# A new static instruction order for the four local-attention and MLP jobs of a fused transformer kernel

**Profiler page.** How to read it: one execution, slowest core, us unless ns; L and a number is a source line. 1 busy time by engine, 2 the same in 40 slices (tenths; PEclk the granted TensorE clock), 3 DMA queues, 4 the chain that set the end, 5 groups by cost and what they waited for, 6 DMA issues and landing times. The chain is left out here.

```text
span 204.3 us, 4030 instructions; the slowest of 8 cores (201.2 to 204.3 us)
## 1 busy us (share of the span) xinstructions
PE 173.9 (85%) x1568; PEld 121.7 (60%) x1568; DVE 136.8 (67%) x311; ACT 115.4 (56%) x216; POOL 44.5 (22%) x52
## 2 busy tenths in 40 slices
PE   8779707689999998999588987899779997799894
PEld 7539704255555456848355756666567566668782
DVE  6699207999984121478748987669885998866332
ACT  2374309457388782454426657855659665686161
POOL 4001850007400000029100660005800067000000
PEclk9999985999999999999969999999999999999999
DMA  4999950021000000003000030000400003000000
GB/s 105 264 286 287 202 125 3 0 61 47 2 7 0 6 0 0 0 18 90 0 3 2 0 81 0 3 0 2 103 6 0 0 3 80 3 0 28 1 0 26
DMA packets 6928, 9.42 MB, mean 46 GB/s; under 512 B 1156, under 2 KB 4926, under 8 KB 6910
## 3 DMA queue, kind: packets, MB, share of 16 engines
q1 hardware_dynamic: 6766, 8.78, 16.7%
q0 software_dynamic: 144, 0.39, 0.9%
HBM read 5.32 MB, written 0.26 MB: 27 GB/s over the span
## 5 line engine op out<-in xcount | busy, mean ns | idle before, releaser
L544 POOL TENSOR_TENSOR pT<-pT 128x512 f32<-128x512 f32 x16 | 20.4, 1274 | 91.2 <-DVE pT L937 86.9
L989 PEld LDWEIGHTS ps<-mean_w 128*128 128x128 f32 x208 | 26.5, 201 | 3.3 <-issue 2.0
L989 PE MATMUL ps<-mean_w 128*128 128x128 f32 x208 | 27.3, 285 | 1.0 <-POOL eps L516 1.0
L972 PE MATMUL ps<-mats,pT 128*128 128x128 f32 x160 | 24.4, 281 | 3.5 <-ACT pT L700 1.5
L634 ACT ACTIVATE pT<-ps 128x512 f32<-128x512 f32 (+1 forms) x48 | 22.5, 524 | 7.8 <-PE ps L1066 7.2
L1023 PE MATMUL ps<-kP,qP 108*128 108x384 bf16 (+2 forms) x64 | 17.6, 326 | 9.0 <-DVE qP L433 7.7
L972 PEld LDWEIGHTS ps<-mats,pT 128*128 128x128 f32 x160 | 18.5, 142 | 10.8 <-issue 4.4
L815 DVE TENSOR_REDUCE negm<-ps 128x1 f32<-128x512 f32 (+2 forms) x48 | 21.5, 504 | 2.4 <-PE ps L1025 2.4
L1209 PE MATMUL ps<-wqkv,hT 128*128 128x512 f32 x32 | 18.1, 648 | 0.4 <-DVE pT L937 0.2
L1023 PEld LDWEIGHTS ps<-kP,qP 108*128 108x128 bf16 x64 | 6.7, 104 | 16.5 <-issue 9.1
L1064 PE MATMUL ps<-qP,kP 111*128 111x384 bf16 (+2 forms) x64 | 16.0, 301 | 0.0
(11 more groups left out here) (144 smaller groups left out, 340.7 us busy)
## 6 DMA issues: line engine op xcount, KB each, us to landing
v_cross<-v_own SPq DMA_DIRECT2D x6, 260.0 KB, 3.2
wqkv<-in_wqkv SPq DMA_DIRECT2D x2, 512.0 KB
w<-in_w SPq DMA_DIRECT2D x2, 341.0 KB
pT<-part SPq DMA_DIRECT2D x5, 128.0 KB, 6.3
rope<-in_rope SPq DMA_DIRECT2D x1, 512.0 KB
wqkv<-in_wqkv SPq DMA_DIRECT2D x2, 256.0 KB
wo<-in_wo SPq DMA_DIRECT2D x2, 256.0 KB
kP<-part SPq DMA_DIRECT2D x4, 128.0 KB, 6.9
```

The source lines that it names most:

```text
L544: pool.tensor_tensor(r[:, u, :], t1[:, u % 2, :], t2[:, u % 2, :], ALU.add).then_inc(f_rope, 1)
L972: last = pe.transpose(bank[:, P * t:P * t + P], src(t), ident)
L989: pe.matmul(ps[:, bank, 0:P], mean_w[:], mean_w[:], start=True, stop=True)
```

**Old kernel.**

- time, median of 3 (lowest to highest): 205.34 us (205.13 to 205.94)
- the profiled execution: time, span of its slowest core: 206.11 us, 204.3 us
- TensorE matmul (PE) busy in that span: 173.9 us, 85%
- vector engine (DVE) busy: 136.8 us, 67%
- ScalarE (ACT) busy: 115.4 us, 56%
- GpSimd (POOL) busy: 44.5 us, 22%

**Computes.**

```python
def _layer(x, wqkv, qs, ksc, wo, lg, lb, w1, b1, w2, b2):
    h = shift_token(x)
    q, k, v = jnp.split(h @ wqkv, 3, axis=-1)          # 8 heads of 64
    q = l2norm(q) * qs
    k = l2norm(k) * ksc
    q, k = rotary_xpos(q, k)
    o = local_attention(q, k, v)                       # windows of 64, one look back
    x = x + o @ wo
    h = shift_token(x)
    h = (h - mu) / jnp.sqrt(var + 1e-05) * lg + lb
    a, g = jnp.split(h @ w1 + b1, 2, axis=-1)
    x = x + (a * jax.nn.gelu(g, approximate=False)) @ w2 + b2
    return x

x = L0_attn_x
x = x + _L0_attn_ref(_layernorm(x), ...)
h = _layernorm(x)
for l in range(2):
    h = _layer(h, ...)
return x + h
```

**Change tried.** The table `STEP` gets new numbers (in units of 10 ns instead of 1 ns, which has no effect on the order), `scores` has one entry for each 128 tokens instead of an unused second one, and the line that reads it follows. No operation is added or removed. The diff, cut to entries of the first two jobs and the parts of the others that hold their last steps:

```diff
 STEP = (
-    {"proj": (534, 2248, 4383, 6594), "square": (1581, 3295, 5430, 7641), "sums": (2249, 4253, 6464, 8468),
-     "sin": (3583, 5587, 7798, 9802), "rope": (4383, 6594, 8820, 11046), "rsqrt": (6594, 10809),
-     "unit": (7819, 10045, 11499, 12421), "turn_qk": (8970, 11196, 12231, 13967),
...
-     "scores": (12667, 14403, 15703, 18296), "shifted": (14157, 15893, 17629, 20991),
...
-     "wo": (27369, 29968), "shift": 0, "mid": 31028, "center": 32028, "ln_square": 32648, "variance": 33758,
-     "ln_rsqrt": 34378, "ln_scale": 35383, "gates": 36360, "values": 38088, "gelu_load": 37146, "gelu": 37147,
-     "hidden": 39694, "w2": 42424, "next": 43944},
-    {"proj": (17439, 20682, 24569, 26512), "square": (18486, 21729, 25616, 27559),
...
-     "turn_qk": (29532, 31054, 34188, 35924), "copy_qk": (30200, 31680, 35193, 36669),
-     "proj_v": (22626, 28675), "copy_v": (23673, 29722), "scores": (32458, 34624, 39388, 40688),
...
-     "values": 88618, "gelu_load": 87676, "gelu": 87677, "hidden": 90224, "w2": 93604, "next": 95094},
...
+    {"proj": (105, 281, 495, 713), "square": (214, 390, 604, 823), "sums": (278, 477, 705, 904),
+     "sin": (410, 610, 837, 1037), "rope": (489, 688, 1007, 1128), "rsqrt": (708, 1136),
+     "unit": (809, 908, 1196, 1273), "turn_qk": (924, 1122, 1378, 1431), "copy_qk": (987, 1186, 1441, 1494),
+     "proj_v": (195, 628), "copy_v": (873, 1036), "scores": (1254, 1673), "shifted": (1388, 1522, 1808, 2064),
...
+     "copy_o": (2478, 2795), "wo": (2625, 2870), "shift": 0, "mid": 2997, "center": 3118, "ln_square": 3185,
+     "variance": 3233, "ln_rsqrt": 3297, "ln_scale": 3393, "gates": 3510, "values": 3690, "gelu_load": 3671,
+     "gelu": 3800, "hidden": 3851, "w2": 3956, "next": 4104},
+    {"proj": (1509, 1913, 2162, 2471), "square": (1619, 2159, 2395, 2581), "sums": (1682, 2254, 2537, 2714),
...
+     "unit": (2690, 3035, 3140, 3264), "turn_qk": (2968, 3164, 3280, 3457), "copy_qk": (3031, 3227, 3380, 3521),
+     "proj_v": (2784, 3021), "copy_v": (2889, 3130), "scores": (3333, 3832), "shifted": (3473, 3606, 3971, 4254),
...
+     "copy_o": (4722, 5121), "wo": (4864, 5190), "shift": 87, "mid": 5315, "center": 5435, "ln_square": 5503,
+     "variance": 5555, "ln_rsqrt": 5630, "ln_scale": 5746, "gates": 5880, "values": 6060, "gelu_load": 6024,
+     "gelu": 6153, "hidden": 6203, "w2": 6326, "next": 6471},
...
+     "unit": (5043, 5142, 5592, 5669), "turn_qk": (5288, 5502, 5774, 5827), "copy_qk": (5352, 5582, 5837, 5890),
+     "proj_v": (5104, 5341), "copy_v": (5400, 5448), "scores": (5650, 6150), "shifted": (5825, 5959, 6323, 6621),
...
+     "copy_o": (7231, 7420), "wo": (7403, 7501), "shift": 4156, "mid": 7641, "center": 7771, "ln_square": 7893,
+     "variance": 7941, "ln_rsqrt": 8018, "ln_scale": 8114, "gates": 8227, "values": 8407, "gelu_load": 10002,
+     "gelu": 8392, "hidden": 8461, "w2": 8673, "next": 8927},
...
+     "proj_v": (7599, 7685), "copy_v": (7704, 7790), "scores": (8050, 8497), "shifted": (8194, 8327, 8637, 8771),
+     "exp": (8339, 8632, 8782, 8939), "turn_p": (8621, 8802, 8934, 9066), "copy_p": (8685, 8866, 8998, 9130),
...
+     "ln_rsqrt": 9920, "ln_scale": 10016, "gates": 10113, "gelu_load": 10131, "gelu": 10260,
+     "hidden": 10095, "w2": 10383, "next": 10529})
...
-                    if k == STEP[j]["scores"][2 * i]:
+                    if k == STEP[j]["scores"][i]:
```

More of the change, by code:

```diff
@@ L103 @@
 STEP = (
-    {"proj": (534, 2248, 4383, 6594), "square": (1581, 3295, 5430, 7641), "sums": (2249, 4253, 6464, 8468),
-     "sin": (3583, 5587, 7798, 9802), "rope": (4383, 6594, 8820, 11046), "rsqrt": (6594, 10809),
-     "unit": (7819, 10045, 11499, 12421), "turn_qk": (8970, 11196, 12231, 13967),
-     "copy_qk": (9596, 11822, 12857, 14593), "proj_v": (1391, 3105), "copy_v": (2438, 4152),
-     "scores": (12667, 14403, 15703, 18296), "shifted": (14157, 15893, 17629, 20991),
-     "exp": (15617, 17353, 19089, 22685), "turn_p": (17003, 20246, 21540, 23483),
-     "copy_p": (17873, 20872, 22207, 24151), "outputs": (19596, 21976, 23919, 25862),
-     "norm": (20436, 22991, 24759, 27488), "turn_o": (25426, 28239), "copy_o": (26094, 28865),
-     "wo": (27369, 29968), "shift": 0, "mid": 31028, "center": 32028, "ln_square": 32648, "variance": 33758,
-     "ln_rsqrt": 34378, "ln_scale": 35383, "gates": 36360, "values": 38088, "gelu_load": 37146, "gelu": 37147,
-     "hidden": 39694, "w2": 42424, "next": 43944},
@@ L115 @@
-    {"proj": (17439, 20682, 24569, 26512), "square": (18486, 21729, 25616, 27559),
-     "sums": (19154, 23546, 26284, 28713), "sin": (22321, 25314, 28043, 30047),
-     "rope": (23121, 26321, 29548, 31054), "rsqrt": (26572, 31156), "unit": (27546, 28547, 31898, 32500),
-     "turn_qk": (29532, 31054, 34188, 35924), "copy_qk": (30200, 31680, 35193, 36669),
-     "proj_v": (22626, 28675), "copy_v": (23673, 29722), "scores": (32458, 34624, 39388, 40688),
[L120 to L135, removed]
-     "values": 88618, "gelu_load": 87676, "gelu": 87677, "hidden": 90224, "w2": 93604, "next": 95094},
@@ L137 @@
[L137 to L147, removed]
+    {"proj": (105, 281, 495, 713), "square": (214, 390, 604, 823), "sums": (278, 477, 705, 904),
+     "sin": (410, 610, 837, 1037), "rope": (489, 688, 1007, 1128), "rsqrt": (708, 1136),
+     "unit": (809, 908, 1196, 1273), "turn_qk": (924, 1122, 1378, 1431), "copy_qk": (987, 1186, 1441, 1494),
+     "proj_v": (195, 628), "copy_v": (873, 1036), "scores": (1254, 1673), "shifted": (1388, 1522, 1808, 2064),
+     "exp": (1542, 1727, 1973, 2209), "turn_p": (1615, 1861, 2046, 2282), "copy_p": (1679, 1925, 2110, 2346),
+     "outputs": (1797, 2098, 2334, 2561), "norm": (1941, 2198, 2481, 2658), "turn_o": (2414, 2732),
+     "copy_o": (2478, 2795), "wo": (2625, 2870), "shift": 0, "mid": 2997, "center": 3118, "ln_square": 3185,
+     "variance": 3233, "ln_rsqrt": 3297, "ln_scale": 3393, "gates": 3510, "values": 3690, "gelu_load": 3671,
+     "gelu": 3800, "hidden": 3851, "w2": 3956, "next": 4104},
@@ new lines @@
+    {"proj": (1509, 1913, 2162, 2471), "square": (1619, 2159, 2395, 2581), "sums": (1682, 2254, 2537, 2714),
+     "sin": (1997, 2386, 2835, 2902), "rope": (2076, 2465, 2914, 3134), "rsqrt": (2630, 3079),
+     "unit": (2690, 3035, 3140, 3264), "turn_qk": (2968, 3164, 3280, 3457), "copy_qk": (3031, 3227, 3380, 3521),
+     "proj_v": (2784, 3021), "copy_v": (2889, 3130), "scores": (3333, 3832), "shifted": (3473, 3606, 3971, 4254),
+     "exp": (3618, 4089, 4285, 4399), "turn_p": (3780, 4172, 4378, 4520), "copy_p": (4040, 4236, 4452, 4590),
+     "outputs": (4108, 4314, 4572, 4800), "norm": (4198, 4397, 4655, 4939), "turn_o": (4658, 5052),
+     "copy_o": (4722, 5121), "wo": (4864, 5190), "shift": 87, "mid": 5315, "center": 5435, "ln_square": 5503,
+     "variance": 5555, "ln_rsqrt": 5630, "ln_scale": 5746, "gates": 5880, "values": 6060, "gelu_load": 6024,
+     "gelu": 6153, "hidden": 6203, "w2": 6326, "next": 6471},
@@ new lines @@
+    {"proj": (4224, 4430, 4710, 4962), "square": (4338, 4540, 4820, 5072), "sums": (4453, 4711, 4994, 5194),
+     "sin": (4586, 4844, 5127, 5418), "rope": (4664, 4922, 5241, 5496), "rsqrt": (4942, 5532),
+     "unit": (5043, 5142, 5592, 5669), "turn_qk": (5288, 5502, 5774, 5827), "copy_qk": (5352, 5582, 5837, 5890),
+     "proj_v": (5104, 5341), "copy_v": (5400, 5448), "scores": (5650, 6150), "shifted": (5825, 5959, 6323, 6621),
+     "exp": (5970, 6441, 6637, 6766), "turn_p": (6274, 6525, 6736, 6887), "copy_p": (6393, 6588, 6819, 6951),
+     "outputs": (6461, 6672, 6950, 7194), "norm": (6565, 6876, 7120, 7276), "turn_o": (7019, 7351),
+     "copy_o": (7231, 7420), "wo": (7403, 7501), "shift": 4156, "mid": 7641, "center": 7771, "ln_square": 7893,
+     "variance": 7941, "ln_rsqrt": 8018, "ln_scale": 8114, "gates": 8227, "values": 8407, "gelu_load": 10002,
+     "gelu": 8392, "hidden": 8461, "w2": 8673, "next": 8927},
@@ new lines @@
+    {"proj": (6582, 6788, 7071, 7261), "square": (6692, 6898, 7181, 7370), "sums": (6755, 6999, 7332, 7453),
+     "sin": (6932, 7176, 7574, 7744), "rope": (7011, 7255, 7653, 7823), "rsqrt": (7279, 7843),
+     "unit": (7376, 7475, 7903, 7980), "turn_qk": (7817, 7870, 7997, 8174), "copy_qk": (7922, 7970, 8101, 8238),
+     "proj_v": (7599, 7685), "copy_v": (7704, 7790), "scores": (8050, 8497), "shifted": (8194, 8327, 8637, 8771),
+     "exp": (8339, 8632, 8782, 8939), "turn_p": (8621, 8802, 8934, 9066), "copy_p": (8685, 8866, 8998, 9130),
+     "outputs": (8854, 8986, 9118, 9198), "norm": (8967, 9069, 9201, 9281), "turn_o": (9262, 9354),
+     "copy_o": (9326, 9418), "wo": (9406, 9504), "shift": 6523, "mid": 9620, "center": 9740, "ln_square": 9808,
+     "variance": 9856, "ln_rsqrt": 9920, "ln_scale": 10016, "gates": 10113, "gelu_load": 10131, "gelu": 10260,
+     "hidden": 10095, "w2": 10383, "next": 10529})
```

**Effect.** Run time went down by 2.8%.

The changed kernel takes 199.92 us (median of 6 runs) against 205.34 us; the ratio is 0.972, with an interval of 0.967 to 0.976, which is 5.8 us less (5.0 to 6.7).

What follows compares the result with a forecast made beforehand. TensorE bounds the last 115 us: head 4.5, centring 3.0 and gates 3.1 us sum to 10.6 at most, two thirds counted. 205.3 - 7.1 + 0.4 = 198.6 us; predicted 198.5, between 195.0 and 202.8 us.

Steps and rivals of the forecast that it cites:

- TensorE's idle time sets what a rearrangement can win: Last 115 us, four jobs: a rearrangement wins only TensorE's idle time there plus lower-clock cost, at most 10.6 us.
- The three waits before the gates: Three TensorE waits before the gates, 3.1 us: go, as scores and transposes stand between variance and gates in first two jobs.
- The three waits before the centring: Before the centring matmul: three TensorE waits, 3.0 us, filled by a transposition and a value projection, or two value projections.
- The head would give nearly all of its 3.5 us of waits and 1.0 us of lower clock: First job's head: 1.15 and 2.35 us of waits plus some 1.0 us of lower clock; nearly all attacked, 4.5 us.
- The third job's gelu would pay part of its table load, 0.4 us: Third job's gelu precedes its table load in the order; 1.28 us falls where last job's exponentials need ScalarE, 0.4 us charged.
- Two thirds of 10.6 us, less 0.4: All TensorE gains, 10.6 us at most; two thirds counted, 7.1 us, for holes and vector engine; 0.4 us load charged.
- nothing else would leave TensorE's path: Beyond the head, centring and gates waits, nothing else leaves TensorE's path; the last job's tail keeps its serial chain.

**Why the prediction was right on the time, and where its steps missed.**

The main cause of the 5.8 us (ratio 0.972, 0.967 to 0.976) is idle time of TensorE that the new order fills behind the first job's centring matmul, the first matmul of its layer norm. From the first projection of the four jobs (two layers, two halves of the tokens) to the end of the last vector operation, a core at full clock took 114.4 us before and 108.75 us with the whole change. With the old order up to the first centring (the head) and the new one behind it, it took 110.3 us. So the order behind the head gave 4.1 us, and the new head 1.5 us on top of that; with the old order behind it the new head gave only 0.3 us. Of the 4.1 us, 2.25 us hang on the order around the layer norms: with that alone put back the kernel took 111.0 us instead of 108.75.

- **TensorE's idle time sets what a rearrangement can win: right.** The instructions stayed, and so did their busy times (173.9 us of matmuls before, 174.9 us after). Added up from the traces, TensorE's waits of over 0.1 us in the four jobs fell from 13.4 to 6.6 us, and their time by 5.6 us.
- **The three waits before the gates (the MLP's first matmuls), 3.1 us, would go: right.** None is left, as the scores (keys times queries) of the next job now stand between variance and gates, and not in the first two jobs alone, as the prediction had it, but in the third too. The waits came back at 3.1 us when the old order around the layer norms was restored. That cost 2.25 us, not 3.1; at the first centring, where the changed kernel waits 1.86 us, that kernel had a transposition and waited 0.44 us ahead of it and 0.80 us behind.
- **The three waits before the centring, 3.0 us, would go: wrong.** 2.5 us remained. The filling work was there, but the vector operation that releases the centring came later: two of its copies took 1.25 and 1.18 us instead of 0.3, because GpSimd was working beside them. With GpSimd held back from those two, the four jobs took 107.4 us instead of 108.75, and 0.90 us of waiting was left, all before the first centring. The step had asked what TensorE would do in the gap, and not what would run beside the copies that end it.
- **The head would give nearly all of its 3.5 us of waits and 1.0 us of lower clock: mis-sized.** Idle time gave 1.5 us: the new order has waits of 1.03, 0.68 and 0.33 us at other places of the head, and 1.86 us before its centring. The lower clock cost up to 1.6 us on the five of eight cores that had it in the profiled execution. In the time of the kernel it is worth less than the 1.0 us: with the old head's idle time filled by matmuls of a constant, without any new order, the clock stayed at 1.00 on all cores and the time fell by 0.45%, some 0.9 us (ratio 0.9955, 0.993 to 0.998). Nor did the change end it: after the wait of 1.86 us one of eight cores fell to the lower clock, and took 110.3 us for the four jobs.
- **The third job's gelu would pay part of its table load, 0.4 us: wrong.** The load still comes right ahead of the gelu and right behind another step of ScalarE. ScalarE and the vector operation that uses the gelu, first before, then in the changed kernel, where the load has come to the gelu's own line:

```profile
178.44 1.28 ACT L659 ACT_TABLE_LOAD   x1
...
179.73 1.19 ACT L664 ACTIVATE kP<-ps,b 128x256 f32<-128x256 f32 x3
...
180.80 1.27 DVE L903 SCALAR_TENSOR_TENSOR kP<-ps,b,kP 128x256 f32<-128x256 f32 x3 [1.29 <-PE ps L1189]
```
```profile
173.35 1.28 ACT L656 ACT_TABLE_LOAD   x1
...
174.64 1.19 ACT L656 ACTIVATE kP<-ps,b 128x256 f32<-128x256 f32 x3
175.22 1.26 DVE L895 SCALAR_TENSOR_TENSOR kP<-ps,b,kP 128x256 f32<-128x256 f32 x3 [0.90 <-ACT kP L656]
```

  In both the gelu starts 1.29 us after the start of its load. Before, the load was hidden behind TensorE's matmuls, for which the vector operation waited; now that operation waits for the gelu, 0.90 us here and 1.23 us in each of the first two jobs. So the load did come into the open, and in three jobs, not in the third alone. But TensorE, which has other work there, waits for this operation only 0.20 us in the first job and not in the third. Nor do the last job's exponentials hold TensorE up: right behind the third job's gelu it waits 0.12 us for one, against 0.51 us before.
- **Two thirds of 10.6 us, less 0.4, is 6.7 us: measured 5.8.** That this is near is in part luck. Less came from the centring and from the head; the charge for the table load did not fall due; and the attention part of the jobs behind the head gave about 1.8 us, where the prediction had said that nothing else would leave TensorE's path. This part shows when the order around the layer norms alone is the old one: behind the head that kernel took 78.75 us, against 80.6 us before the change, with as many matmuls from centring to centring. One wait in it is that for an exponential ahead of transposes, before the change:

```profile
131.53 0.66 PE L972 MATMUL ps<-mats,pT 128*128 128x128 f32 x4 [0.99 <-ACT pT L700]
```

  Neither the changed kernel nor the one with the old order around the layer norms has it.

**What to carry to other kernels.**

When in-order engines share a static order, list the waits of the busiest engine and ask for each what the new order puts there; then ask the same for the instruction that releases it, on its own engine and with its neighbours at work. Here a wait that stayed although work had been put into it pointed to a releaser that had become slower. Times between fixed points that every core passes (here the centring matmuls) repeated to 0.05 us, while the time of the whole program moved by more than 1 us, so small parts of a change are best priced there.

**What the runs showed of the hardware that was not expected.**

- Small vector operations can cost more for their neighbour than for their size: in the changed kernel a `tensor_scalar` on 128x16 elements took 0.86 us instead of 0.17 and a copy 1.25 us instead of 0.29, and each ended 0.03 to 0.17 us after GpSimd's operation beside it. With GpSimd held back, that copy took 0.29 us. The reverse was seen too: an addition of GpSimd took 1.68 us instead of 1.27 beside an operation of the vector engine.
- In one program and one execution, the same idle time of TensorE (about 2.35 us) was followed by the lower of the two clock levels, 1.2 GHz (granted 0.50), on five cores and not on the other three, which kept 1.00 through the head. It cost those five 1.3 to 1.6 us. After the new order's wait of 1.86 us one core of eight fell, and with the new head alone two of the six cores that count; after 0.90 us, with GpSimd held back, none of eight did.
